# A wide router with its logits turned afterwards, filler matmuls, and a new order of down chunks between the batches

## The edit

The router becomes wide: the router weights are the stationary operand and the 512 tokens stream past (4 products of 512 columns, giving 9 rows of logits). VectorE copies the rows to SBUF (`keep_logits`), and TensorE turns them into token order with 4 small products against the identity (`logits_turned`), now in the other PSUM bank. VectorE's softplus is cut in two, with `keep_logits` between the halves. In links 0 to 2 the router moves ahead of the dt projection's tiles 2 and 3, and one chunk of downs moves ahead of tiles 0 and 1, with another behind tiles 2 and 3. In link 0 alone TensorE runs 64 filler matmuls ahead of the x projection and 20 behind it. In link 3 three chunks, not two, lie behind the variance and ahead of the router, one between router and turned logits, and one, not two, behind each turn of rows.

```diff
+        logit_row = mbuf[:, 0, :]
...
+            def keep_busy(bank, n):
+                for _ in range(n):
+                    pe.matmul(bank[:, 0:P], ones16[:], ones16[:], start=True, stop=True, skip_group_check=True)
+
             def x_projection(bb):
                 pe.wait_ge(s["xp_ok"], ET * bb + ET)
+                if bb == 1:
+                    keep_busy(ps_y[0], 64)
...
             def router(bb):
-                pe.wait_ge(s["xnorm"], ET * (bb + 1))
+                for e in range(ET):
+                    pe.wait_ge(s["xnorm"], ET * bb + e + 1)
+                    last = pe.matmul(ps[0][0:R, :], rout[:, e, :], tb[:, e, :], start=(e == 0), stop=(e == ET - 1))
+                last.then_inc(s["logit_rows"], 1)
+
+            def logits_turned(bb):
+                pe.wait_ge(s["rows_ok"], bb + 1)
                 for t in range(ET):
-                    for e in range(ET):
-                        last = pe.matmul(ps[0][:, t * 16:t * 16 + R], tb[:, e, t * P:(t + 1) * P], rout[:, e, :],
-                                         start=(e == 0), stop=(e == ET - 1))
+                    last = pe.matmul(ps[1][:, t * 16:t * 16 + R], logit_row[0:R, t * P:(t + 1) * P], ident[0:R, 0:R],
+                                     start=True, stop=True, skip_group_check=True)
                 last.then_inc(s["logits"], 1)
...
                 if ahead:
                     x_projection(bb + 1)
+                    if bb == 0:
+                        keep_busy(ps_y[1], 20)
+                    some_downs(1)
                     dt_projection(bb + 1, (0, 1))
+                    router(bb)
+                    dt_projection(bb + 1, (2, 3))
                     some_downs(1)
-                    dt_projection(bb + 1, (2, 3))
-                    router(bb)
+                    logits_turned(bb)
                     some_downs(CH)
                 else:
-                    some_downs(2)
+                    some_downs(3)
                     router(bb)
+                    some_downs(1)
+                    logits_turned(bb)
                     for t in range(ET):
                         turn(bb, t)
-                        some_downs(2)
+                        some_downs(1)
...
+            def softplus_rest(bb):
+                n = ET * bb
                 for e in range(ET):
                     ve.wait_ge(s["x_ok"], n + e + 1)
                     ve.tensor_tensor(delta[:, e, :], delta[:, e, :], st[:, e // 2, e % 2, :], ALU.subtract).then_inc(s["corr_ok"], 1)
...
+            def keep_logits(bb):
+                ve.wait_ge(s["logit_rows"], bb + 1)
+                ve.tensor_copy(logit_row[0:R, :], ps[0][0:R, :]).then_inc(s["rows_ok"], 1)
...
                 if ahead:
                     row_stats(bb + 1)
                     softplus(bb + 1)
+                keep_logits(bb)
+                if ahead:
+                    softplus_rest(bb + 1)
                 route_logits(bb)
                 if ahead:
                     softplus_end(bb + 1)
```

More of the change, by code:

```diff
@@ L277, in program @@
             ctx_in xn_in xt_in bn_stats bn_aggr ln1 rstd_ok shift_ok z_ok tz_ok gate_ok inproj xp_ok conv tanh_u u_ok
-            xproj_ok xdbl_ok bc_stored dt_ok dtv_ok e1_ok ln_ok x_ok corr_ok delta_ok y_init
+            xproj_ok xdbl_ok bc_stored dt_ok dtv_ok e1_ok ln_ok x_ok logit_rows rows_ok corr_ok delta_ok y_init
             front_ok dbu_first dbu_ready da_n scan_n prod_ready y_pe
@@ L844, in expert_step @@
                     expert_down(i - 1, 1 - slot, expert_of(i - 1), not (isinstance(i, int) and i <= 2))
-            def keep_busy(n):
-                for _ in range(n):
-                    pe.matmul(ps[1][:, 0:P], ones16[:], ones16[:], start=True, stop=True)
             pe.wait_ge(s["const_dve"], 5)
-            keep_busy(40)
+            keep_busy(ps[1], 40)
             pe.wait_ge(s["win_in"], 16)
             in_projection(0, range(ET))
-            keep_busy(60)
+            keep_busy(ps[1], 60)
             pe.wait_ge(s["consts"], NCONST)
@@ L1326, in normed @@
                     ve.tensor_tensor(tb[:, e, :], tb[:, e, :], act_a, ALU.mult).then_inc(s["xnorm"], 1)
+            def keep_logits(bb):
+                ve.wait_ge(s["logit_rows"], bb + 1)
+                ve.tensor_copy(logit_row[0:R, :], ps[0][0:R, :]).then_inc(s["rows_ok"], 1)
             def route_logits(bb):
                 ve.wait_ge(s["logits"], bb + 1)
-                ve.tensor_copy(lg[:, :, 0:R], ps[0][:, 0:64].rearrange("p (t c) -> p t c", t=ET)[:, :, 0:R])\
+                ve.tensor_copy(lg[:, :, 0:R], ps[1][:, 0:64].rearrange("p (t c) -> p t c", t=ET)[:, :, 0:R])\
                     .then_inc(s["lg_ok"], 1)
@@ L1581, in _ @@
             softplus(0)
+            softplus_rest(0)
             ve.wait_ge(s["row_ids"], 1)
```

## The computation

```python
def ssm(ctx, z, ...):                      # per batch: DI = 512 channels, L = 512 steps, 16 states
    x = einsum('ed,bld->bel', in_proj_w, ctx)
    u = silu(conv4(x) + conv_b)
    x_dbl = einsum('ke,bel->bkl', x_proj_w, u)              # 48 rows: dt_lo, B, C
    delta = softplus(dt_proj_w @ dt_lo + dt_proj_b)
    state = state * exp(delta * A) + delta * u * B ; y = sum(state * C)    # over L steps
    return (y + D * u) * silu(z)

def moe(x):                                # x: tokens x 512, normed
    shared = (silu(x @ sh_gate.T) * (x @ sh_up.T)) @ sh_down.T            # 1408 wide
    probs = softmax(x @ router_weight.T); top2, renormalised
    out = sum over experts e: (silu(gate_e) * up_e) @ down_e.T * combine[:, e]   # 8 experts, 352 wide
    return out + sigmoid(x @ shared_gate_w.T) * shared

x = x + tanh(g_xattn) * ssm(ctx, layernorm(x)); x = x + tanh(g_ffn) * moe(layernorm(x))
```

## Where the time went without the edit

| what | value |
|---|---|
| device time, median of 3 | 1131.11 us |
| profiled execution | 1126.64 us, span 1124.8 us |
| mean granted TensorE clock | 0.942 |
| TensorE matmul busy | 1021.6 us (91%) |
| VectorE busy | 801.2 us (71%) |
| ScalarE busy | 597.2 us (53%) |
| GpSimd busy | 549.1 us (49%) |
| chain that ended last | PE 58%, DVE 20%, issue 9%, ACT 7%, DMA 4% |

### One profiled run, no edit

How to read it: one execution, slowest core, us unless ns; L and a number is a source line. 1 busy time by engine, 2 the same in 40 slices (tenths; PEclk the granted TensorE clock), 3 DMA queues, 4 the chain that set the end, 5 groups by cost and what they waited for, 6 DMA issues and landing times.

```text
span 1124.8 us, 13696 instructions
## 1 busy us (share of the span) xinstructions
PE 1021.6 (91%) x4434; PEld 501.7 (45%) x4435; DVE 801.2 (71%) x1059; ACT 597.2 (53%) x859; POOL 549.1 (49%) x273
## 2 busy tenths in 40 slices
PE   7497787799999999999999999888999899999995
PEld 4133232444444444444444443345444466666662
DVE  5898998789998678999868899931897322222221
ACT  3676555678774737777375876542336222222221
POOL 0297770468891147789026788610011244444442
PEclk8599998599999889999989999997999999999998
DMA  5455532443432335332235433242874587877773
GB/s 188 152 176 196 209 120 66 152 155 108 132 94 75 106 113 187 117 102 97 68 105 163 151 108 112 102 170 108 298 292 157 144 134 130 134 138 135 133 131 49
DMA packets 88225, 154.81 MB, mean 138 GB/s; under 512 B 47521, under 2 KB 48033, under 8 KB 87153
## 3 DMA queue, kind: packets, MB, share of 16 engines
q1 hardware_dynamic: 76848, 120.38, 34.2%
q0 software_dynamic: 11328, 33.82, 13.7%
HBM read 116.43 MB, written 27.53 MB: 128 GB/s over the span
## 4 chain that ended last, share of the span: by engine, by line
PE 58%; DVE 20%; issue 9%; ACT 7%; DMA 4%; SPq 0%; POOLq 0%; DVEq 0%; ACTq 0%
PE acc L802 13%; PE ps_gu L675 12%; DVE land L1285 10%; PE acc L616 9%; PE acc L697 7%; PE ps_gu L827 7%; PE ps L637 2%; DVE w L1292 2%; PE ps_gu L585 2%; DVE land L1209 2%; DMA down_split<-wdown 2%; PE ps_gu L601 1%; ACT L1023 1%; PE ps L624 1%; PE ps L816 1%
## 5 line engine op out<-in xcount | busy, mean ns | idle before, releaser
L1707 POOL TENSOR_TENSOR land<-land 128x1024 f32<-128x1024 f32 x124 | 382.9, 3092 | 190.6 <-DVE land L1269 99.5
L1285 DVE TENSOR_TENSOR_SCAN land<-ps,land 128x512 f32<-128x512 f32 x256 | 298.1, 1205 | 5.7 <-ACT ps L981 5.2
L981 ACT ACTIVATE ps<-land,amat 128x512 f32<-128x512 f32 x256 | 173.4, 687 | 144.9 <-DVE land L1285 144.5
L675 PE MATMUL ps_gu<-xh,wup 128*128 128x512 f16 x704 | 218.2, 379 | 12.7 <-ACT mbuf L1023 11.5
L616 PE MATMUL acc<-w,ident 128*128 128x512 f32 x384 | 185.9, 608 | 8.6 <-DVE w L1292 8.6
L802 PE MATMUL acc<-land,wup 128*128 x936 | 153.7, 315 | 3.9 <-issue 3.9
L675 PE MATMUL ps_gu<-xl,wup 128*128 128x512 f16 x352 | 133.6, 380 | 0.0
L1292 DVE TENSOR_TENSOR w<-land 128x1024 f32<-128x1024 f32 x96 | 129.5, 1349 | 4.5 <-PE acc L616 3.0
L675 PEld LDWEIGHTS ps_gu<-xh,wup 128*128 128x128 f16 x704 | 68.8, 98 | 117.1 <-issue 47.2
L1770 POOL DMA_INDIRECT out_rows<-wdown,listed x39 | 62.0, 1590 | 120.1 <-ACT wdown L1065 116.2
L802 PEld LDWEIGHTS acc<-land,wup 128*128 128x128 f16 x936 | 90.6, 98 | 54.3 <-issue 4.4
(11 more groups left out here) (207 smaller groups left out, 1387.3 us busy)
## 6 DMA issues: line engine op xcount, KB each, us to landing
land<-bc_dram SPq DMA_DIRECT2D x32, 1024.0 KB, 5.6
wup<-up_split SPq DMA_DIRECT2D x44, 512.0 KB, 3.4
w<-w_raw SPq DMA_DIRECT2D x11, 768.0 KB, 7.2
wdown<-down_split SPq DMA_DIRECT2D x32, 256.0 KB, 2.9
land<-x_up POOLq DMA_DIRECT2D x10, 704.0 KB, 6.6
up_split<-wup SPq DMA_DIRECT2D x11, 512.0 KB, 2.7
land<-x_nat SPq DMA_DIRECT2D x4, 1024.0 KB, 5.1
land<-x_t SPq DMA_DIRECT2D x4, 1024.0 KB, 7.4
```

What stands on the lines that cost most here:

```text
L675: last = pe.matmul(bank[:], wup[:, slot, at:at + P], rhs[:, k, :], start=(n == 0), stop=(n == UPS // 2 - 1), skip_group_check=True)
L981: act.activation(ps[n], delta[:, e, :], ACT.Exp, scale=amat[:, e, 2 * t + n:2 * t + n + 1])\
L1285: ve.tensor_tensor_scan(st[:, e % 2, n, :], ps[n], dbu[:, e % 2, n, :], 0.0, ALU.mult, ALU.add).then_inc(s["scan_n"], 1)
L1707: pool.tensor_tensor(dbu[:, e % 2, :, :], du[:, e:e + 1, :].broadcast_to([P, 2, L]), bc[:, t % 2, 0:2, :], ALU.mult).then_inc(s["dbu_ready ...
```

## A guess before measuring

TensorE was taken to set the end of links 1 to 3, ScalarE and VectorE that of link 0. The terms, 2.5 - 3.5 - 3 - 5 = -9 us, gave 1122 us, range 1112 to 1132.

## On the chip

The edit saved 1.0% of the run time.

The changed kernel took 1116.91 us (median of 10 runs, 1109.97 to 1119.30), the kernel before 1127.44 us (10 runs, 1125.16 to 1134.32). The ratio is 0.9898, with a 95% interval of 0.9872 to 0.9925: 10.5 us, or 1.0%, faster.

The account below looks back on a forecast made before the run.

Parts of the forecast that it names:

- Link 3, forecast 5 us: Last link: one more chunk in TensorE's wait, a shorter router and an earlier last load take 5 us off.
- about 9 us for TensorE: Link 3: 2.6 of 3.68 us idle filled, router shortened from 6.99, 3.23 us load wait removed; about 9 us.
- The saving of the wide router: Link 1: narrow router 6.27 us becomes 3.63 plus about 1.2 for turning rows, saving TensorE some 1.5 us.
- Links 1 and 2, forecast 3.5 and 3: TensorE could gain over 4 us in link 1, VectorE limits it; 3.5 us off link 1, 3 off link 2.
- VectorE's slack of 4.30 us: Link 1: VectorE idles 4.30 us until the downs are done, limiting the gain; its new copy adds about 0.6.
- The chunk that ran at 4.45 us: Link 1: if filling the 2.07 us wait keeps the clock up, this chunk comes back toward 2.6 us.
- Link 0, forecast 2.5 us longer: Link 0: the 3.6 us router stands ahead of dt tiles 2 and 3, softplus waits; adds 2.5 us.
- fillers gain little there: Link 0: the x projection's 6.61 us at the low clock hide behind ScalarE's queue, so fillers gain little.
- The way to the other side: Link 0's dt tiles end 6 us late, links 1 and 2 give 1 each, link 3's gain lost: about 1135 us.

## Review

### Why the prediction was right in its direction and size, and which steps missed

The forecast was 1122 us, 9 us below the 1131.11 us then known; measured were 1116.91 us, 10.5 us below 1127.44. The larger chance, 0.58, was on a change within 1%; the measured ratio, 0.9898, lies just beyond, and its interval on both sides of it. By links, the stretches between two scan stages, the forecast was +2.5, -3.5, -3 and -5 us and the profiles show +3.6, -3.5, -2.2 and -9.5. The total came close in part by luck: link 3 was forecast 4.5 us too small, links 0 and 2 together 1.9 us too well, and of the 5.1 us between 1122 and 1116.91, 3.7 are the kernel before, whose median of three runs lay that much above that of its ten.

**The main cause.** One chunk of the shared MLP's down products (12 matmuls) more ahead of the last link's router fills TensorE's wait for the normed rows. With the new order of chunks alone, the narrow router kept, the kernel took 1113.18 us against 1126.08 us before, and the last link fell from 56.2 to 46.8 us, exactly as in the changed kernel: this order is the whole gain of the change. Over that link (link 3) the same 218 matmuls took 42.06 us for 48.13, at a granted clock of 0.96 for 0.85, and TensorE stood idle 4.70 us for 8.12: 6.1 us of clock and 3.4 of waits. Moving chunks only behind the router left the link at 55.3 us; 64 filler matmuls in the wait, with no work moved, brought it to 52.1. The Trainium skill's page "TensorE: Matmul & The Clock Gate", in its section "HAM oscillation — how this bites in real kernels", describes this pattern, a wait long enough to drop the clock so that the work behind it starts at half rate; the trace agrees (router 6.99 us behind a 3.68 us wait, 3.74 us once the wait is filled).

**Link 3, forecast 5 us, measured 9.5: the step that was mis-sized.** The forecast had about 9 us for TensorE and cut it to 5, since the expert weights' transfers and splits behind it looked nearly full and ScalarE turns its rows in its own order. The transfers were not the limit: in the profiled pair everything up to the first up matmul behind this link had brought 16.3 us (the links 11.6, the rest in stretches whose code is the same), and at the first expert matmuls of the chain, 93 us further on, 16.2 us of it were still there. GpSimd's loads of expert pieces wait for TensorE's downs, and they moved with them, here the kernel before and the changed one:

```profile
771.87 1.33 POOL L1742 DMA_DIRECT2D land<-x_up  x2 [13.02 <-PE acc L697]
```

```profile
754.34 1.33 POOL L1769 DMA_DIRECT2D land<-x_up  x2 [2.34 <-PE acc L710]
```

ScalarE's order did cost a wait of 2.45 us and a chunk at the low clock (4.44 us). A stage that is paced by the engine that gets faster moves along. The 9 us had a slip as well: 2.6 us of filled wait, the router's 6.99 less 3.6 us and the last chunk's 3.23 us make 9.2, but that leaves out the 1.2 us estimated for turning the logits.

**The saving of the wide router, not as forecast.** The forecast took some 1.5 us off TensorE in each link, from a narrow router of 6.27 us, a wide one of 3.6 and 1.2 for turning the logits. The last two sizes were right (3.60 and 1.05 us), but the first was a router at a mean granted clock of 0.57. At the full clock the narrow router took 3.74 us, so the wide one is no less work, and what it can give is the clock and, in the last link, a start on the first normed row instead of the fourth. That gain is largely the one that the chunk order gives as well. The wide router with the old chunk order gave 5.0 us in the last link and 1118.11 us in all; with the new order there it gives nothing more. In links 1 and 2 it and its place ahead of two of the four dt tiles are worth 3.5 us by the profiles (132.9 us for the two links; 136.5 with the chunk order alone), and link 0 takes 3.7 us back. In sum the four links are 244.2 us with it and 244.1 without.

By time it looks worse than that: the chunk order alone took 1113.18 us, 12.9 below its before, and the whole change 1116.91, 10.5 below its own. The intervals of the two ratios overlap, so this isn't settled. The profiled run of the changed kernel was its fastest, 1109.97 us. Both near relatives of it (one without fillers, one with link 0's router moved back) lost 2.3 us in the second scan stage, where the clock fell behind a wait of about 2.03 us; in the other six profiles it stayed at 1.00 behind the same wait; whether the wide router brings that on or chance does, no run here shows.

**Links 1 and 2, forecast 3.5 and 3, measured 3.5 and 2.2.** The reading of the limit held: VectorE's slack of 4.30 us ahead of finishing the batch was used up to 0.52 in link 1, and in link 2 it no longer waits at all. The chunk that ran at 4.45 us runs at 2.76. What was not foreseen is that TensorE now waits 2.58 us for VectorE's copy of the logits. One reading of a link is no better than 1 or 2 us: link 1, with the same code, took 67.6, 67.0 and 65.9 us in three profiles.

**Link 0, forecast 2.5 us longer, measured 3.6.** The mechanism was right: the router ahead of dt tiles 2 and 3 holds up softplus. It was priced at 3.6 us, but behind a 3.17 us wait it ran at a mean granted clock of 0.57 and took 6.24. With the router put back behind the tiles in this link alone, the link took 61.9 us for 64.5. That fillers gain little there held: without them the kernel took 1117.56 us, not told apart from 1116.91.

**The way to the other side.** The forecast's way to 1135 us asked for three things at once: a low clock in link 0 in spite of the fillers, only 1 us each from links 1 and 2, and the last link's gain lost in the expert transfers. The low clock did come, but links 1 and 2 gave 3.5 and 2.2 us, and nothing was lost behind link 3.

### What to carry to other kernels

Where TensorE waits for another engine, put ready work into the wait: it pays for its own time and again for the clock of what is behind it, here 9.5 us for one chunk of 2.6 us, with the order behind it changed to suit. Fillers bring back the clock (6.0 us) but move nothing forward, so other waits grow and 4.2 us are left; in link 0, where a wait of 3.17 us followed them, no gain could be seen. Before a new form is credited with a shorter time, compare the two at the same clock: here 3.74 us against 3.60 and 1.05. Two remedies for the same low clock don't add up, so test each alone before paying for both.

### What the runs showed of the hardware that was not expected

The granted clock fell without a wait. In link 2 of the kernel before, TensorE had not waited since its dt projection at 567.24 us and was back at a clock of 1.00. The narrow router, 32 matmuls of 9 columns, each with fresh float32 weights, started at 575.40 us, and 1.6 us into it the clock fell to 0.50, that is from 2.4 to 1.2 GHz, while TensorE was busy all the time. The wide router behind the same work, 512 columns with 9 columns of weights, kept the clock at 1.00. With the chunk order alone it fell 0.5 us into the same router, and the chunk behind took 4.91 us, not 2.76. "Busy" in a profile is thus no sign that the clock will hold. Nor is the narrow router alone enough: behind 64 fillers in link 3 it held 1.00 and took 3.74 us. Whether the dt matmuls ahead of it in link 2 have a part in the fall was not tested.

The clock is also no fixed function of the wait. Behind the same wait of 2.02 to 2.04 us in the third scan stage it fell in six profiles and held in two, which makes 117.7 or 115.4 us of the same code.

Fillers can be cheap to place: 64 products of 128 columns took 3.74 us, 58 ns each. The Trainium skill's page "TensorE: Matmul & The Clock Gate", in its section "Wait — 56ns, not 53.3ns?", gives 55.6 ns at the full clock, which the trace bears out within 3 ns.
